# Attention scores of two units at a time in four 64x64 quarters of TensorE, with a fixed order of work per batch element

### Which function is being tuned?

```python
def _L0_xattn_ref(query, key, value, Wq, bq, Wk, bk, Wv, bv, Wo, bo):
    # query (32, 56, 128); key = value = ctx_1024 (32, 1500, 128); HEADS = 16, HEAD_DIM = 8
    q = (query @ Wq.T + bq).reshape(B, Lq, HEADS, HEAD_DIM).transpose(0, 2, 1, 3)
    k = (key @ Wk.T + bk).reshape(B, Lk, HEADS, HEAD_DIM).transpose(0, 2, 1, 3)
    v = (value @ Wv.T + bv).reshape(B, Lk, HEADS, HEAD_DIM).transpose(0, 2, 1, 3)
    energy = jnp.einsum('bhqd,bhkd->bhqk', q, k) / jnp.sqrt(jnp.float32(E))
    attn = jax.nn.softmax(energy, axis=-1)
    out = jnp.einsum('bhqk,bhkd->bhqd', attn, v)
    out = out.transpose(0, 2, 1, 3).reshape(B, Lq, E)
    return out @ Wo.T + bo
```

### What was edited?

Each head has its own half of the 128 rows of the stacked keys and queries: 8 dimensions by 8 slots, six for the parts and two spare. The score of a pair of units is four products of 64 rows by 64 columns for each 500 keys, one in each quarter of TensorE, into two PSUM banks. VectorE reduces both banks in one instruction. The four banks `ring` hold scores two by two, and the projections of keys and values use banks 2 and 3 of it between scores. The rows for the maxima are spare slots of the first half, rows 0, 1 and 32, so ScalarE copies them in two pieces. The exponent's output is laid out unit by unit. All six copies of key parts come straight from the split parts, each into 16 partitions at a stride of 8. Each element runs in four slots, one for each pair of units, on every engine in one written order with a semaphore for each step. The diff, cut:

```diff
+SLOTS = 8
+SPARE = SLOTS - STACK
+HR = HD * SLOTS
+MROWS = HR // 2 + 1
+DOUBLES = (slice(0, 2), slice(2, 4))
...
-        kstack = sb("kstack", SR + MR, 2, UNITS, KEYS, dtype=BF16)
+        kstack = sb("kstack", D, 2, UNITS, KEYS, dtype=BF16)
...
-        pT = turned[0:KW, :].rearrange("p (t q) -> p t q", t=KT)
+        pT = turned[0:KW, :].rearrange("p (u t q) -> p u t q", u=UNITS, t=KT)
...
-        ps = [ctx.enter_context(nc.psum_tensor(f"ps{p}", [D, 3, 512], F32)) for p in range(2)]
-        pw = ctx.enter_context(nc.psum_tensor("pw", [D, 2, 512], F32))
-        scores, turned_scores = ps
...
+        ring = ctx.enter_context(nc.psum_tensor("ring", [D, 4, 512], F32))
+        turned_scores = ctx.enter_context(nc.psum_tensor("turned", [D, 3, 512], F32))
+        sums = ctx.enter_context(nc.psum_tensor("sums", [D, 512], F32))
+        pv_sums = sums[:, :2 * UW].rearrange("p (r q) -> p r q", r=2)
+        max_rows = sums[0:MROWS, 2 * UW:4 * UW].rearrange("p (u q) -> p u q", u=2)
...
+            def place(half, i, bp):
+                of_half = slice(half * D // 2, (half + 1) * D // 2)
+                for r in range(STACK):
+                    if K_PARTS[r] == i:
+                        sp.dma_start(kstack[slot_rows(r), bp, half * HALF:(half + 1) * HALF, :], kpart[i][of_half, :]
+                                     ).then_inc(S[f"k_placed{half}{i}"], 16)
...
-                def score(g, h, n):
-                    for j in range(KC):
-                        if j != 1 and n is not None:
-                            pe.wait_ge(S["max_done"], 2 * n - 1 + j // 2)
-                        r = mm(scores[0:UW, j, :KCW], qstack[h][0:SR, g, :, :], kstack[0:SR, h, g, j * KCW:(j + 1) * KCW],
-                               start=True, stop=True)
-                        if j:
-                            r.then_inc(S["s_ready"], 1)
+                def score(i, j, h, banks):
+                    pe.nop(nofuse=True)
+                    for u in range(2):
+                        for s in range(2):
+                            rows, of_pair = slice(s * HR, (s + 1) * HR), 2 * i + u
+                            columns, at = (2 * of_pair + s) * N, (s + u) % 2 * HR
+                            r = mm(ring[at:at + HR, banks.start + u, :KCW], qroom[h][rows, columns:columns + HR],
+                                   kstack[rows, h, of_pair, j * KCW:(j + 1) * KCW], start=True, stop=True)
+                    r.then_inc(S[f"s_ready{i}{j}"], 1)
...
+                def element(it, h):
...
+                        score(0, 0, h, DOUBLES[0])
+                    if live(local, -1):
+                        pe.wait_ge(S["rows_done2"], b)
+                        turned_score(4, 1 - h)
+                    if live(local, 0):
+                        pe.wait_ge(S["v_done2"], b + 1)
+                        score(0, 1, h, DOUBLES[1])
+                    if live(local, -1):
+                        pe.wait_ge(S["max_parts3"], b)
+                        turn_max(3)
+                        pe.wait_ge(S["rows_done3"], b)
+                        weigh_values(0, 0, 1 - h)
+                    if live(local, 0):
+                        pe.wait_ge(S["max_done00"], b + 1)
+                        score(0, 2, h, DOUBLES[0])
+                    if live(local, -1):
+                        pe.wait_ge(S["exp_done4"], b)
+                        turned_score(5, 1 - h)
...
+                    if live(local, 0):
+                        turn_max(0)
+                    if live(local, 2):
+                        if live(local, 0):
+                            pe.wait_ge(S["max_done11"], b + 1)
+                        pe.wait_ge(S[f"ctx_in{h}"], ctx_loads(layer, it, h, 2))
+                        project_k(0, h, 2)
+                        project_k(1, h, 3)
+                    if live(local, 0):
+                        keys_placed(pe, 1, 0, b + 1)
+                        keys_placed(pe, 1, 1, b + 1)
+                        keys_placed(pe, 1, 2, b + 1)
+                        pe.wait_ge(S["max_done12"], b + 1)
+                        score(2, 0, h, DOUBLES[0])
+                        pe.wait_ge(S["rows_done0"], b + 1)
+                        turned_score(0, h)
+                        if live(local, 2):
+                            pe.wait_ge(S["k_done1"], b + 3)
+                        score(2, 1, h, DOUBLES[1])
+                        pe.wait_ge(S["max_parts1"], b + 1)
+                        turn_max(1)
+                    if live(local, -1):
+                        if live(local, 0):
+                            pe.wait_ge(S["rows_done1"], b + 1)
+                        if tail(local) and live(local, -1):
+                            pe.wait_ge(S["exp_done7"], b)
+                        weigh_values(1, 0, 1 - h)
...
+                def copy_rows(i, h):
+                    for at, parts in ((0, 2), (HR // 2, 1)):
+                        r = nc.scalar.copy(qstack[h][at:at + parts, 2 * i:2 * i + 2, :, :],
+                                           max_rows[at:at + parts].rearrange("p u (s q) -> p u s q", s=2))
+                    r.then_inc(S[f"rows_done{i}"], 1)
...
+                def maxima(i, j, h, banks):
+                    at = h * UNITS + 2 * i
+                    V.tensor_reduce(bankmax[:, at:at + 2, j], ring[:, banks, :KCW], AX.X, ALU.max).then_inc(S[f"max_done{i}{j}"], 1)
```

More of the change, by code:

```diff
@@ L46 @@
 Q_PARTS = (0, 0, 0, 1, 1, 2)
-Q_FIRST, Q_AGAIN = (0, 3, 5), ((1, 0), (2, 0), (4, 3))
 Q_STEPS = 4 * CHUNKS
 STACK = len(K_PARTS)
[L51 to L62, removed]
+K_USES = [K_PARTS.count(i) for i in range(3)]
+SLOTS = 8
[3 more added lines that the diff above has]
+DOUBLES = (slice(0, 2), slice(2, 4))
 FIRST_BANKS = (2, 3, 7)
@@ L214, in weights, with keys_placed, slot_rows, live @@
             eng.wait_ge(S[group], 16 * len(weights_of[group]))
+        def keys_placed(eng, half, i, elements):
+            eng.wait_ge(S[f"k_placed{half}{i}"], elements * (16 * K_USES[i]))
+        def slot_rows(r):
+            return slice(SPARE + r, D, SLOTS)
         block = ctx.enter_context(nc.Block())
[L220 to L230, removed]
+        def live(local, ahead):
+            return not isinstance(local, int) or 0 <= local + ahead < B
+        def tail(local):
+            return isinstance(local, int) and local >= B - 2
+        def ctx_loads(layer, it, h, ahead):
+            return 16 * (PAIRS * layer + it + ((h + ahead) // 2 + 1))
         def group_loop(eng, body):
@@ L238, in group_loop, with element_loop @@
                 body(GROUPS - 2 + p, p, p == 1)
-        def pair_loop(eng, body):
-            body(0, True, False)
+        def element_loop(eng, element):
+            for h in range(2):
+                element(0, h)
             with eng.Fori(1, PAIRS - 1) as it:
-                body(it, False, False)
-            body(PAIRS - 1, False, True)
+                for h in range(2):
+                    element(it, h)
+            for local in range(B - 2, B + 2):
+                element(local // 2, local % 2)
         @block.sync
@@ L259, in load_late @@
                 for half in range(2):
-                    sp.wait_ge(S[f"k_stack{half}"], 16 * K_MOVES * B * (layer + 1))
+                    for i in range(3):
+                        keys_placed(sp, half, i, B * (layer + 1))
                 for n in kroom:
@@ L263, in load_late @@
                 for n in ctx_room:
-                    sp.wait_ge(S["kv_ready"], LAYER_PIECES * (layer + 1))
+                    for j in range(KC):
+                        sp.wait_ge(S[f"v_ready{j}"], B * (layer + 1))
                     sp.dma_start(w[n], d[n]).then_inc(S[group], 16)
@@ L303, in stack_queries @@
                     sp.wait_ge(S["q_parts"], CHUNKS * (layer + 1))
[L304 to L311, removed]
+                if i == 0 and not layer:
+                    sp.wait_ge(S["q_zero"], 1)
+                for r in range(STACK):
+                    if Q_PARTS[r] == i:
+                        sp.dma_start(qall[slot_rows(r), :, rows], qpart[i][:, rows]).then_inc(S["q_first"], 16)
             def cross(layer):
@@ L318, in cross @@
                 if layer:
[L319 to L349, removed]
@@ L351, in cross @@
-                pair_loop(sp, body)
+                    sp.wait_ge(S["st_ready7"], B * layer)
+                for half in range(2):
+                    sp.wait_ge(S["k_part0"], B * layer + 1)
+                    place(half, 0, 0)
+                    sp.wait_ge(S["k_part1"], B * layer + 1)
+                    place(half, 1, 0)
+                    sp.wait_ge(S["k_part2"], B * layer + 1)
+                    place(half, 2, 0)
+                def element(it, h):
+                    local = 2 * it + h
+                    b = B * layer + local
+                    if not isinstance(it, int):
+                        for value in (b - 1, b + 1, b + 2, b + 3):
+                            sp.compute_val(value)
```

(222 more changed lines are left out.)

448 lines of the change are left out of this document (178 added, 270 removed).

### What does the profiler show before the change?

One profiled execution on the slowest core, in us unless ns is written; L12 is line 12 of the kernel. 1 busy time (PEld: TensorE's weight loads), 2 busy tenths in 40 slices (PEclk: granted clock), 3 DMA queues, 4 the chain that ended last, 5 costly groups with the idle time before them and its releaser, 6 DMA issues.

```text
span 1998.0 us, 59528 instructions
## 1 busy us (share of the span) xinstructions
PE 1839.8 (92%) x23936; PEld 1293.9 (65%) x23936; DVE 1320.3 (66%) x2536; ACT 1131.4 (57%) x1521; POOL 879.9 (44%) x357
## 2 busy tenths in 40 slices
PE   6968899999999999996898867999999999999988
PEld 4736677777777777764343535777777777777763
DVE  4754677777777777773233445777777777777752
ACT  2125576666666666662333234667666666666653
POOL 4145365555555555520000353555655555555500
PEclk8878899999999999997899978999999999999999
DMA  2047777777777777640000066777767777767610
GB/s 83 0 80 123 128 133 142 128 136 129 133 130 140 127 128 139 129 102 1 0 0 31 4 117 122 132 132 127 135 136 133 128 137 130 136 132 136 124 36 19
DMA packets 60230, 207.66 MB, mean 104 GB/s; under 512 B 16137, under 2 KB 19089, under 8 KB 53777
## 3 DMA queue, kind: packets, MB, share of 16 engines
q1 hardware_dynamic: 60176, 206.90, 55.0%
HBM read 54.35 MB, written 0.92 MB: 28 GB/s over the span
## 4 chain that ended last, share of the span: by engine, by line
PE 76%; ACT 6%; DMA 6%; issue 5%; DVE 4%; SPq 2%; POOL 1%; ACTq 0%; POOLq 0%; DVEq 0%; PEldq 0%
PE pw L502 15%; PE ps L471 14%; PE ps L484 13%; PE pw L447 9%; PE pw L451 8%; DMA ctx_room<-ctxT_dram 5%; ACT v L747 4%; PE pw L629 3%; PE ps L641 3%; PE pw L512 1%; PE pw L494 1%; ACT pT L765 1%; PE ps L378 1%; DVE pT L894 1%; SPq L311 1%
## 5 line engine op out<-in xcount | busy, mean ns | idle before, releaser
L984 DVE TENSOR_REDUCE bankmax<-ps 112x1 f32<-112x1000 f32 (+1 forms) x1024 | 913.5, 934 | 381.1 <-PE ps L471 353.9
L765 ACT ACTIVATE pT<-ps 128x1344 f32<-128x1344 f32 x512 | 660.9, 1291 | 300.6 <-PE ps L484 300.2
L484 PEld LDWEIGHTS ps<-qstack,kstack 99*128 99x128 bf16 x6144 | 350.2, 98 | 175.8 <-ACT pT L765 75.3
L471 PE MATMUL ps<-kstack,qstack 96*112 96x500 bf16 x1536 | 432.1, 390 | 26.8 <-DVE bankmax L984 26.3
L484 PE MATMUL ps<-qstack,kstack 99*128 99x112 bf16 x6144 | 391.9, 214 | 11.2 <-ACT pT L765 10.6
L502 PE MATMUL pw<-pT,v 128*32 128x112 f32 x12288 | 354.2, 264 | 2.8 <-ACT pT L765 2.8
L502 PEld LDWEIGHTS pw<-pT,v 128*32 128x32 f32 x12288 | 292.0, 111 | 27.1 <-ACT pT L765 3.1
L1144 POOL TENSOR_TENSOR kroom<-kT,w_zero 128x1500 bf16<-128x1500 f32 x64 | 171.9, 2686 | 304.5 <-DMA kstack<-kroom 272.6
L1131 POOL TENSOR_TENSOR qstack<-qall,w_mask 96x896 bf16<-96x896 f32 (+1 forms) x64 | 107.3, 1676 | 362.4 <-PE ps L484 344.8
L471 PEld LDWEIGHTS ps<-kstack,qstack 96*112 96x112 bf16 x1536 | 169.4, 132 | 127.1 <-DVE bankmax L984 43.7
L451 PE MATMUL pw<-w_c_wv,ctx_room 128*128 128x128 f32 x1536 | 221.9, 288 | 12.5 <-ACT v L747 2.7
(11 more groups left out here) (166 smaller groups left out, 1383.8 us busy)
## 6 DMA issues: line engine op xcount, KB each, us to landing
kstack<-kroom SPq DMA_DIRECT2D x384, 187.5 KB, 6.0
ctx_room<-ctxT_dram SPq DMA_DIRECT2D x64, 750.0 KB, 6.3
kstack<-kstack SPq DMA_DIRECT2D x128, 375.0 KB, 5.8
kstack<-kstack SPq DMA_DIRECT2D x128, 187.5 KB, 4.2
qall<-cT SPq DMA_DIRECT2D x48, 42.0 KB, 3.6
qall<-qall SPq DMA_DIRECT2D x6, 336.0 KB, 10.6
kroom<-m_w_dram SPq DMA_DIRECT2D x1, 1024.0 KB
ctx_room<-m_w_dram SPq DMA_DIRECT2D x1, 1024.0 KB
```

The source lines that it names most:

```text
L471: r = mm(scores[0:UW, j, :KCW], qstack[h][0:SR, g, :, :], kstack[0:SR, h, g, j * KCW:(j + 1) * KCW], start=True, stop=True)
L484: r = mm(turned_scores[0:KW, kt // TPC, kt % TPC * UW:(kt % TPC + 1) * UW], kstack[:, h, g, AT[kt]:AT[kt] + KW], qstack[h][:, g, :, :], st ...
L765: nc.scalar.activation(pT[:, :, g * UW:(g + 1) * UW].rearrange("p (j t) q -> p j t q", j=KC), turned_scores[0:KW, :, :TPC * UW].rearrange( ...
L984: V.tensor_reduce(bankmax[:, k16:k16 + 1, j], scores[0:UW, 2 * j:2 + j, :KCW], AX.XY, ALU.max).then_inc(S["max_done"], 1)
```

### How fast was the old version?

| what | value |
|---|---|
| time, median of 3 runs | 1999.4 us (1997.76 to 2005.73) |
| time of the profiled execution | 1999.79 us |
| its span | 1998.0 us |
| PE busy (share of the span) | 1839.8 us (92%) |
| VectorE (DVE) busy | 1320.3 us (66%) |
| ScalarE (ACT) busy | 1131.4 us (57%) |
| GpSimd (POOL) busy | 879.9 us (44%) |
| DMA, packets' time as a share of 16 engines | 55% |

### What was predicted before the run?

TensorE was taken to bound the element loops, at 23.1 us an element; halved score time saves 2.3 us by 64 elements, 147 us, with new and dropped waits nearly cancelling, giving 1855 us, range 1785 to 1945 us.

### What happened to the run time?

Change in run time: +3.2%.

The changed kernel takes 2063.0 us (median of 4 runs, 2058.8 to 2066.9) against 1998.6 us for the kernel before, a ratio of 1.032 (95% interval 1.028 to 1.037). It is slower.

The account below looks back on a forecast made before the run.

Parts of the forecast that it names:

- a saving of 2.3 us an element: In the score products of the element loops: four side by side take half of 4.6 us off, 147 us over 64 elements.
- new and dropped waits that cancel: In the element loops: waits added by the fixed order and the shorter wait for value copies were to nearly cancel.
- The new waits: Twice an element, between a turn of maxima and a value product, TensorE waits for both row copies, about 0.7 us each.
- The wait that was to go in exchange: In the element loops: the wait for value copies through a single bank, 5.3% of the chain or 1.2 us, should mostly go.
- The premise, that four products run side by side: In the scores: four products side by side, so a pair of units takes about the time of one.
- VectorE's work hardly changed: In the maxima: 14.4 us of reductions an element for 14.9; with splits some 17 us, below TensorE.
- The strongest way to slower: Quarters run only two at a time, scores save nothing, new round trips of two us an element stay: 128 us more, about 2125.
- the rest of the kernel stays: Outside the element loops: no change in time was forecast.

### Why was the prediction wrong?

The prediction was faster by 147 us, 1855 us, with at most 1945; the kernel became slower by 64 us, 2063 us. Its sum was a saving of 2.3 us an element of work for TensorE, with new and dropped waits that cancel. Neither term came out, and the waits decide the sign: from 400 to 666 us an element has 1.0 us less of TensorE's work than before and 2.3 us more in which TensorE stands idle.

**The main cause of the slower kernel is that TensorE waits for ScalarE's copies of the maxima.** The prediction said that the fixed order makes TensorE stand twice an element until two row copies are done, 0.7 us each, and that this and the shorter waits for value copies "nearly cancel". Moving the value products behind the next score work, with nothing else changed, took 71 us off; making one row copy a pair instead of two (the smallest part of each maximum isn't copied), with nothing else changed, took 57 us off; both together brought the kernel from 1.032 of the time before to 0.982.

Both sides of "nearly cancel" were mis-sized. The new waits are one of 0.77 and one of 1.14 us an element, 1.9 instead of 1.4, because in the longer one the copies, which take 0.67 us, stand behind an exponent in ScalarE's queue for another 0.4; waits for exponents, maxima and key copies, which the prediction gave no price, add 0.7 us an element. The wait that was to go in exchange, 1.2 us an element, was hardly there. It was read from the 5.3% of the chain that the value copies held, but during these copies TensorE did other products. The projections of values in the kernel before, 400 to 666 us, with the idle time in front of them in the last column:

```profile
L451 PE MATMUL pw<-w_c_wv,ctx_room 128*128 128x128 f32 x280 | 40.0, 286 | 1.8
...
L451 PEld LDWEIGHTS pw<-w_c_wv,ctx_room 128*128 128x128 f32 x280 | 33.9, 191 | 5.7 <-ACT v L747 5.7
```

In 11.5 elements that is 0.16 us an element for the products and 0.5 for their weight loads; all of TensorE's products together stood idle for only 0.4 us an element, so no more than that could come off.

**The saving of the quarters was mis-sized: 2.3 us an element forecast, 0.65 to 0.8 measured.** With the quarters undone and the order kept the kernel took 2118.3 us, 49 us more; in the kernel with the two waits shortened the same step cost 42 us. The premise, that four products run side by side, holds: issuing each group twice lengthened its step on the chain from 0.34 to 0.55 us, so four products stream in 0.21 us. But the sum took a group of quarters to cost half of what two whole products cost, and left out what lies around it: 0.13 us of each group is paid once whatever it holds, and twelve turned products behind a group take 0.70 us instead of 0.59. Per element that is 12 x 0.13 and 8 x 0.11, 2.4 us, the size of the whole forecast saving. Against it stands an entry that whole products pay too: two of them take 0.56 us behind value products and 0.42 otherwise, which four times an element is 0.56 us. An estimate from these steps for an element of the changed kernel is 2.52 us of stream saved (12 x 0.21), less 2.44, plus 0.56: 0.64 us, about what was measured. The Trainium skill, page "TensorEngine Tiling (Array Packing)", section "Key Properties", says that changing the tiling mode drains TensorE. The trace agrees in the lengths of these steps; that a drain is what fills the 0.13 us isn't shown by a run.

**What held.** VectorE's work hardly changed (1197 ns for the reduction of 1000 columns, 1313.7 us busy against 1320.3), and the wait for copies of values left the chain, 5.3% before, though little time went with it. The strongest way to slower that the prediction named had two parts: quarters only two at a time, which isn't what happened, and round trips of two us an element that stay, which is close to the 1.9 us measured. That the rest of the kernel stays didn't hold: outside the two loops the changed kernel is 22.8 us shorter, which no run explains, and without which it would be slower still.

**The account.** The rest of the change without the quarters costs 5.7 hundredths, about 113 us; the quarters give back 2.45, about 49 us; the sum is the measured 3.2. TensorE's clock isn't the cause: in the two loops it was granted 0.98 and 0.97 of full speed before (160 to 800 and 1130 to 1850 us) and 1.00 and 0.99 after. Of the 5.7 hundredths, moving the value products and dropping the second copy take off 5.35: with the quarters undone as well, that kernel is at 1.003. What it would take to bring the full saving to the end of the kernel wasn't tried: with both waits shortened the exponents (11.7%) and the maxima (5.0%) still stand in the chain.

### What carries over to other kernels?

In a loop with a fixed order on every engine, price a new wait from the end of the work that feeds the other engine to the end of that engine's answer, with what stands in its queue between: here 0.67 us of copies made waits of 0.77 and 1.14 us, and an order that put other ready work ahead of the waits was worth 71 us. Set off against it only time in which the waiting engine stands idle: 5.3% of the chain ran through ScalarE's value copies, while TensorE was idle for less than 2% of that stretch. Price a change of TensorE's array layout by the step on the chain from its first weight load to the next work's first product, and multiply by the number of changes; twelve short visits an element gave back most of a halved stream time, so a split array wants long groups.

### What did the runs show of the hardware?

The kernel with every score group issued twice was 269 us slower than the changed kernel (a single run), where 768 groups of 0.21 us more are 161 us. The twice-issued groups add 6144 instructions for TensorE, and the DMA queue that the profile calls instruction moved more. The line of the changed kernel first, then that of the kernel with doubled groups (packets, MB, share of 16 engines):

```profile
q8 instruction: 42, 0.69, 0.1%
```

```profile
q8 instruction: 209, 3.42, 0.6%
```

From 300 to 800 us, in the first layer's loop, this queue moved nothing in the changed kernel and 73 packets, 1.20 MB, in the kernel with doubled groups. The chain of the latter, 300 to 500 us, has gaps there in which TensorE waited for nothing that the profile shows, about 6 us in every 62 us, the two elements of one turn of the loop:

```profile
363.28 1.97 issue
368.13 3.81 issue
373.08 2.47 PE sums L497 x48
...
425.36 2.19 issue
429.41 4.69 issue
435.24 2.47 PE sums L497 x48
```

The value products behind the gaps take 2.47 us instead of 1.29: from 373 to 376 us the granted clock was 0.51 of full speed, its lower level of 1.2 GHz. Over the whole run it was 0.944 against 0.974. In the second layer's loop the queue moved less, 41 packets in 700 us, and time of that kind holds less, 3.4% of the chain (1450 to 2250 us) instead of 10.7% (250 to 1050 us). From first to last exponent that loop is 88 us longer than in the changed kernel (879.2 and 790.7 us), where 384 groups of 0.21 us are 81, and the first is 174 us longer (963.7 and 789.3 us). So most of the excess over 161 us is in the loop with more transfers of instructions. That the larger loop body is loaded anew at each turn fits this; it wasn't tested by itself, and why the two loops differ stays open.
